# The shared expert of a MoE layer as token tiles between the routed experts

## The edit

The shared expert leaves the image steps. The second norm's output of all images is kept (`h2T` has eight parts now), and the shared expert runs as 16 tiles of 128 tokens, four ahead of the pairs and one after every second pair, through the same stages as a pair. Its hidden rows stay in `s_ht`; its down product, with plain `ws_d`, starts the accumulation of the last sums, so `gb` is applied there to both. The stages of a pair stand two turns apart instead of one, with four buffers. To make room the weight ring shrinks from 18 to 14 pairs (nine quads instead of seven are loaded while pairs run), the buffers of the last loads from six to five, and the attention residual is written in place.

```diff
-RING = 18
-YBUF = 6
+RING = 14
+YBUF = 5
 WBUF = 16
 OBUF = 14
 XBUF = 18
 AHEAD = 14
 QUADS = RING // 2
+TILES = B * NT
+LEAD = 4
 NBUF = 2
+EBUF = 4
...
+def expert_order():
+
+    items = [("tile", t) for t in range(LEAD)]
+    for q in range(PAIRS):
+        items.append(("pair", q))
+        t = LEAD + q // 2
+        if q % 2 and t < TILES:
+            items.append(("tile", t))
+    return items
+
+
+ORDER = expert_order()
+ITEMS = len(ORDER)
+AT = [n for n, (kind, _) in enumerate(ORDER) if kind == "pair"]
...
-        x2 = [sb(f"x2_{i}", [P, NT, C]) for i in range(2)]
...
-        h2T = sb("h2T", [P, KC, N])
+        h2T = sb("h2T", [P, B, KC, N])
...
-        s_exp = sb("s_exp", [F, N])
-        s_gu = s_exp
-        s_h = sb("s_h", [F, N])
+        s_h = sb("s_h", [F, 4, T])
+        s_ht = sb("s_ht", [F, TILES, T])
...
-        xt = [x2[0][:, i].rearrange("p (k r) -> p k r", k=KC) for i in range(NBUF)]
-        e_exp = [z1[:, i, 0:F] for i in range(NBUF)]
-        e_gu = [z2[:, i, 0:F] for i in range(NBUF)]
-        e_h = [sh_g[:, i, 0:F] for i in range(NBUF)]
-        e_ht = [s_h[:, 0:P], s_h[:, P:N]]
+        xt = [w_qkv[:].rearrange("p k n -> p (k n)")[:, C * i:C * i + C].rearrange("p (k r) -> p k r", k=KC) for i in range(EBUF)]
+        e_exp = [z1[:, i % 2, P * (i // 2):P * (i // 2) + F] for i in range(EBUF)]
+        e_gu = [z2[:, i % 2, P * (i // 2):P * (i // 2) + F] for i in range(EBUF)]
+        e_h = [sh_g[:, i % 2, P * (i // 2):P * (i // 2) + F] for i in range(EBUF)]
+        e_ht = [s_h[:, i] for i in range(EBUF)]
...
-            for q in range(-1, PAIRS + 2):
-                step(q)
+            for n in range(-2, ITEMS + 4):
+                step(n, item("pair", n + 2), item("pair", n), item("tile", n), item("pair", n - 2), item("tile", n - 2),
+                     item("pair", n - 4))
+
+        def item(kind, n):
+
+            return ORDER[n][1] if 0 <= n < ITEMS and ORDER[n][0] == kind else None
+
+        def quad_loads(slot):
+
+            return 48 * ((PAIRS // 2 - 1 - slot) // QUADS + 1)
...
-                load_quad(QUADS + k, k)
+                load_quad(QUADS + k, k % QUADS)
...
-            def gate_shared(b):
-
-                pool.wait_ge(S["ld_gb"], 16)
-                pool.wait_ge(S["ld_shared"], 80)
-                seen(pool, S["dn_done"], b - 1)
-                g.tensor_tensor(ws_gated[b % 2], ws_d[:], gb_all[0:F, b], ALU.mult).then_inc(S["ws_ready"], 1)
...
-            def tanh_shared(b):
-
-                act.wait_ge(S["gu_done"], b + 1)
-                seen(act, S["sg1"], b)
-                a.activation(s_exp[:], gate_bank(b)[0:F, 0:N], ACT.Tanh, scale=0.5).then_inc(S["sg_exp"], 1)
...
+            def expert_step(n, ahead, pair, tile, pair_h, tile_h, done):
+                if 0 <= n < ITEMS:
+
+                    act.wait_ge(S["gup"], n + 1)
+                    a.activation(e_exp[n % EBUF], e_gups[n % NBUF][:, 0:F], ACT.Tanh,
                                  scale=0.5).then_inc(S["ge_exp"], 1)
+                if 2 <= n < ITEMS + 2:
+
+                    m = n - 2
+                    act.wait_ge(S["htp"], m + 1)
+                    copy(e_ht[m % EBUF] if tile_h is None else s_ht[:, tile_h], e_hts[m % NBUF]).then_inc(S["ht_taken"], 1)
+                if done is not None:
+
+                    act.wait_ge(S["dnp"], done + 1)
+                    act.wait_ge(S["wcol_ready"], done + 1)
+                    seen(act, S[f"st_put{done % 2}"], 16 * ((done - OBUF) // 2 + 1))
+                    copy(e_out[done % OBUF], e_dn[done % NBUF], wcol[done % WBUF][:, 0:1]).then_inc(S["e_evac"], 1)
+
+            pair_steps(expert_step)
...
+                    last = v.scalar_tensor_tensor(out=x_all[:, NT * b + i], in0=ps_a[:, C * i:C * i + C], scalar=fac[:, i:i + 1],
...
-            def shared(b):
-
-                dve.wait_ge(S["sg_exp"], b + 1)
-                v.scalar_tensor_tensor(out=s_gu[:], in0=s_exp[:], scalar=1.0, in1=gate_bank(b)[0:F, 0:N], op0=ALU.add,
-                                       op1=ALU.mult).then_inc(S["sg1"], 1)
-                dve.wait_ge(S["sg1"], b + 1)
-                seen(dve, S["dn_done"], b)
-                v.scalar_tensor_tensor(out=s_h[:], in0=s_gu[:], scalar=0.5, in1=gate_bank(b)[0:F, N:2 * N], op0=ALU.mult,
-                                       op1=ALU.mult).then_inc(S["sh_ready"], 1)
-
-            def shared_out(b, par):
-
-                dve.wait_ge(S["dn_done"], b + 1)
-                v.tensor_tensor(pre[:, NT * b:NT * b + NT], shared_bank(b)[:, 0:NT * C].rearrange("p (i c) -> p i c", i=NT),
-                                x2[par][:], ALU.add).then_inc(S["pre_ready"], 1)
...
+            def expert_step(n, ahead, pair, tile, pair_h, tile_h, done):
+                if ahead is not None:
+
+                    dve.wait_ge(S["xtp"], ahead + 1)
+                    if ahead >= EBUF:
+                        dve.wait_ge(S["gup"], AT[ahead - EBUF] + 1)
+                    v.tensor_copy(xt[ahead % EBUF].rearrange("p k r -> p (k r)"), e_xt[ahead % NBUF]).then_inc(S["xt_taken"], 1)
+                if 0 <= n < ITEMS:
+
+                    bank, m = n % NBUF, n % EBUF
+                    dve.wait_ge(S["ge_exp"], n + 1)
+                    v.scalar_tensor_tensor(out=e_gu[m], in0=e_exp[m], scalar=1.0, in1=e_gups[bank][:, 0:F],
                                            op0=ALU.add, op1=ALU.mult).then_inc(S["silu_step"], 1)
+                    dve.wait_ge(S["silu_step"], n + 1)
+                    seen(dve, S["htp"], n + 1 - EBUF)
+                    v.scalar_tensor_tensor(out=e_h[m], in0=e_gu[m], scalar=0.5, in1=e_gups[bank][:, F:2 * F],
                                            op0=ALU.mult, op1=ALU.mult).then_inc(S["gh_ready"], 1)
+                if ahead is not None:
+
+                    x, w = ahead % XBUF, ahead % WBUF
+                    seen(dve, S["e_evac"], ahead + 1 - WBUF)
                     for half in range(2):
                         rows = slice(SLOTS * half, SLOTS * half + SLOTS)
+                        e = 2 * ahead + half
                         last = v.tensor_scalar(wcol[w][rows], xr[x][rows, C + e:C + e + 1], ROUTE_SCALE, None, ALU.mult)
                     last.then_inc(S["wcol_ready"], 1)
 
+            pair_steps(expert_step)
...
-            def gate_up(b):
-                if b == B - 1:
-                    pe.wait_ge(S["h2_ready"], B - 1)
-                for g_ in range(2):
-                    for k in range(KC):
-                        last = mm.matmul(gate_bank(b)[0:F, N * g_:N * g_ + N], ws_gu[:, k, g_], h2T[:, k],
-                                        start=(k == 0), stop=(k == KC - 1))
-                last.then_inc(S["gu_done"], 1)
-
-            def shared_down(b):
-                pe.wait_ge(S["sh_ready"], b + 1)
-                pe.wait_ge(S["ws_ready"], b + 1)
-                if b < B - 2:
-                    pe.wait_ge(S["state_ready"], b + 3)
-                else:
-                    pe.wait_ge(S["pre_ready"], B - 2)
-                    pe.wait_ge(S["f5"], B)
-                for i in range(NT):
-                    last = mm.matmul(shared_bank(b)[:, C * i:C * i + C], s_h[:, T * i:T * i + T], ws_gated[b % 2], start=True, stop=True)
-                last.then_inc(S["dn_done"], 1)
...
+            pe.wait_ge(S["ix_ready"], 2)
+            pe.wait_ge(S["h2_ready"], B)
+            pe.wait_ge(S["lg_exp"], B)
             pe.wait_ge(S["slots_ready"], B)
 
...
+            def expert_step(n, ahead, pair, tile, pair_h, tile_h, done):
+                if ahead is not None:
+                    pe.wait_ge(S[f"ld_xr{ahead % XBUF}"], 16 * (ahead // XBUF + 1))
+                    seen(pe, S["xt_taken"], ahead - 1)
                     for k in range(KC):
+                        last = mm.transpose(e_xt[ahead % NBUF][:, P * k:P * k + P], xr[ahead % XBUF][:, k:C:KC], ident[:])
                     last.then_inc(S["xtp"], 1)
+                if done is not None:
+                    slot = done % RING
+                    pe.wait_ge(S["ht_taken"], n - 3)
+                    seen(pe, S["e_evac"], done - 1)
+                    for half in range(2):
+                        rows = slice(SLOTS * half, SLOTS * half + SLOTS)
+                        last = mm.matmul(e_dn[done % NBUF][rows, :], e_ht[(n - 4) % EBUF][:, rows],
+                                         ed[:, slot // 2, 2 * (slot % 2) + half], start=True, stop=True)
+                    last.then_inc(S["dnp"], 1)
+                if 2 <= n < ITEMS + 2:
+                    m = n - 2
+                    pe.wait_ge(S["gh_ready"], m + 1)
+                    seen(pe, S["ht_taken"], m - 1)
+                    mm.transpose(e_hts[m % NBUF], e_h[m % EBUF], ident[:]).then_inc(S["htp"], 1)
+                if pair is not None:
+                    slot = pair % RING
+                    pe.wait_ge(S["xt_taken"], pair + 1)
 
                     if slot % 2 == 0:
```

(98 more changed lines are left out.)

24 lines of the change are left out of this document (1 added, 23 removed).

## What the kernel has to compute

```python
h = _layernorm(x) * (1 + ca) + sa
x = x + ga * _L0_attn_ref(h, ...)
h = _layernorm(x) * (1 + cb) + sb
x = x + gb * _L0_ffn_ref(h, ...)
...
# _L0_ffn_ref: 64 experts, 6 for each token, capacity 48, F = 96
router_logits = x @ gate_w
topk_w, topk_ids = _grouped_topk(router_logits, bias)
y = _routed_moe(x, topk_w, topk_ids, w_gate, w_up, w_down)
shared = silu(x @ ws_gate) * (x @ ws_up) @ ws_down
return y + shared
```

## The kernel as it stood

| what | value |
|---|---|
| device time, median of 3 | 385.86 us (384.32 to 385.97) |
| the profiled execution | 385.97 us, its span 384.2 us |
| busy: PE, DVE, ACT, POOL | 300.4, 231.0, 137.7, 126.7 us |
| chain that ended last | PE 44%, DMA 21%, DVE 17%, issue 7%, POOL 6% |
| granted TensorE clock, whole span | 0.86 |
| first gather issued | 232.03 us |
| last scatter landed | about 352 us |

### Profiler output for the unedited kernel

One profiled execution on the slowest core, in us unless ns is written; L12 is line 12 of the kernel. 1 busy time (PEld: TensorE's weight loads), 2 busy tenths in 40 slices (PEclk: granted clock), 3 DMA queues, 4 the chain that ended last, 5 costly groups with the idle time before them and its releaser, 6 DMA issues.

```text
span 384.2 us, 7091 instructions
## 1 busy us (share of the span) xinstructions
PE 300.4 (78%) x2496; PEld 217.2 (57%) x2496; DVE 231.0 (60%) x926; ACT 137.7 (36%) x376; POOL 126.7 (33%) x148
## 2 busy tenths in 40 slices
PE   3699899989899898998987627999479989300574
PEld 2585778868778686786866524555234444100453
DVE  3856475788698887968779874555222343000586
ACT  4423314315656535565356460344212332200000
POOL 6220041130311303012122006755557877663000
PEclk9999998989999999899999655899855685855699
DMA  5950549495193692521310002599994544545995
GB/s 155 346 200 0 172 81 242 161 209 167 41 245 121 166 241 56 153 72 52 109 38 2 34 35 76 123 277 273 255 261 81 89 84 67 56 52 110 414 407 199
DMA packets 51715, 56.88 MB, mean 148 GB/s; under 512 B 3949, under 2 KB 48088, under 8 KB 51680
## 3 DMA queue, kind: packets, MB, share of 16 engines
q1 hardware_dynamic: 34224, 36.37, 34.0%
q0 software_dynamic: 5632, 8.26, 12.4%
q10 hardware_dynamic: 11824, 11.80, 8.8%
HBM read 39.08 MB, written 17.34 MB: 147 GB/s over the span
## 4 chain that ended last, share of the span: by engine, by line
PE 44%; DMA 21%; DVE 17%; issue 7%; POOL 6%; ACT 4%; SPq 1%; POOLq 0%; DVEq 0%; ACTq 0%
DVE scm L879 8%; DMA egu<-y_dram 5%; PE ps_s L1327 5%; PE ps_a L1245 4%; PE ps_b L1254 4%; PE ps_c L1278 4%; DMA y_dram<-oT,y_ix 4%; PE ps_o L1348 3%; DMA y_dram<-osq,y_ix 3%; DMA y_dram<-k_eo,y_ix 3%; PE ps_s L1378 3%; PE ps_s L1494 3%; PE ps_s L1363 2%; PE ps_a L1266 2%; DMA scm<-h_dram,tok_ix 2%
## 5 line engine op out<-in xcount | busy, mean ns | idle before, releaser
L879 DVE TENSOR_TENSOR scm<-ps_s,decay 128x2048 f32<-128x2048 f32 x16 | 36.7, 2291 | 23.7 <-PE ps_s L1327 23.7
L1494 PE MATMUL ps_s<-egu,x 128*64 128x192 f32 x256 | 36.3, 415 | 0.0
L1520 PE MATMUL ps_a<-egu,ident 128*128 128x256 f32 x32 | 9.6, 452 | 31.1 <-DVE egu L1132 31.1
L570 ACT ACTIVATE h_both<-rise,place 128x128 bf16<-128x128 f32 x91 | 27.5, 402 | 4.3 <-DVE place L989 4.3
L444 POOL TENSOR_TENSOR w_gated<-w_proj,ga_row 128x512 f32<-128x512 f32 x8 | 10.2, 1274 | 53.7 <-PE ps_s L1327 34.6
L433 POOL TENSOR_TENSOR fac<-fin,half_exp 128x2 f32<-128x2 f32 x8 | 5.5, 689 | 67.8 <-DVE fin L854 67.8
L667 ACT ACTIVATE z<-ps_s 128x96 f32<-128x96 f32 x32 | 8.0, 250 | 54.9 <-PE ps_s L1494 54.9
L1132 DVE TENSOR_TENSOR egu<-egu 128x1024 f32<-128x1024 f32 x7 | 8.6, 1224 | 31.1 <-DMA egu<-y_dram 31.0
L1110 DVE SCALAR_TENSOR_TENSOR z<-z,ps_s 128x96 f32<-128x96 f32 x32 | 8.1, 254 | 30.0 <-ACT z L667 30.0
L1520 PEld LDWEIGHTS ps_a<-egu,ident 128*128 128x128 f32 x32 | 6.8, 224 | 33.7 <-issue 28.6
L1494 PEld LDWEIGHTS ps_s<-egu,x 128*64 128x64 f32 x256 | 19.9, 167 | 8.9 <-issue 4.5
(11 more groups left out here) (259 smaller groups left out, 748.9 us busy)
## 6 DMA issues: line engine op xcount, KB each, us to landing
y_dram<-y_zeros ACTq DMA_DIRECT2D x8, 1024.0 KB, 5.2
egu<-y_dram SPq DMA_DIRECT2D x16, 512.0 KB, 10.4
egu<-in_L_ffn_w_gate SPq DMA_DIRECT2D x16, 384.0 KB, 7.4
egu<-in_L_ffn_w_up SPq DMA_DIRECT2D x16, 384.0 KB, 8.7
ed<-in_L_ffn_w_down SPq DMA_DIRECT2D x16, 384.0 KB, 10.3
h_dram<-h2row SPq DMA_DIRECT2D x8, 320.0 KB, 2.4
pre<-in_L_attn_x SPq DMA_DIRECT2D x8, 256.0 KB, 6.2
out<-pre ACTq DMA_DIRECT2D x7, 256.0 KB, 6.1
```

Source lines behind the costliest of these rows:

```text
L570: last = a.activation(ramp[:, n], rise[:], ACT.Relu, bias=place[:, n // TOPK, n % TOPK:n % TOPK + 1])
L879: v.tensor_tensor(scm[:].rearrange("p r j q t -> p (r j q t)"), ps_s[:].rearrange("p r n -> p (r n)"), decay[:].rearrange("p r j q t -> p ...
L1494: last = mm.matmul(e_gups[n][rows].rearrange("p (g f) -> p g f", f=F), xt[n][:, k, rows], egu[:, slot // 2, :, 2 * (slot % 2) + half, k], ...
L1520: last = mm.matmul(ysum[b % 2][:, C * i:C * i + C], ident[:], y[:, i, j], start=(j == 0), stop=(j == 1))
```

## Timing with the edit

New time over old: 0.982, so faster.

The changed kernel took 384.57 us in the median of 12 executions (377.17 to 395.82), the kernel before, beside it, 385.91 us in 12 (383.19 to 392.96). A second job gave 387.38 us in 10 (375.58 to 395.30) against 386.55 us in 18 (380.68 to 390.52), with a ratio of 0.990 (0.982 to 0.998): there the median of all is not lower. The forecast was 367 us, 356 to 379.

What follows compares the result with a forecast made beforehand. TensorE was taken to set the time of the image steps, and the scatter-adds the end of the expert stage. The terms, 385.9 - 17 - 1 + 4 + 2 - 3 + 1, were given as 367 us, range 356 to 379.

Steps and rivals of the forecast that it cites:

- 18 us before the first gather: Image steps and serial stretch behind them: expert stage starts some 17 to 18 us earlier, 7 x 2.4 = 17 us plus 1 us.
- The gate and up product at the end of a step: Image steps, directly ahead of the next projection: counted in full, about 2.2 us a step with missing records, over seven steps.
- The down product, a quarter booked: Image steps, where TensorE then waits for the mask: costs 1.1 us a step, a quarter of it counted as gain.
- The last images' shared work: Serial stretch before the experts: shared work of the last two images leaves it, 1 us gained.
- The expert stage: Scatter-adds end it, not TensorE; most of the work of twelve tiles, 22 us on TensorE, hides in gaps.
- two more quads of weights: Expert stage: 2.4 MB more load there and hold scatters up, 4 us charged.
- pairs slowed by tiles: Expert stage: pairs slowed late by tiles, 2 us charged.
- stages two turns apart: Expert stage: a pair's stages two turns apart help only at the high clock, 3 us gained.
- The last sums: End of the kernel: a product each, hidden behind their loads, and one buffer less, 1 us lost.
- The rival, 391 us: Expert stage: TensorE at low clock throughout, pairs and tiles take 136 us; slower by over 0.5% was given 0.07.

## Afterwards

### Why the prediction was wrong

The main cause: the image steps gave less than half of what was booked for them. The forecast was 18 us before the first gather (17 in the steps, 1 in the router's stretch behind them). The shorter of two profiled executions, of 379.5 us, has the first gather 7.6 us earlier, at 224.4 us instead of 232.0; the longer one, of 389.0 us, has it 1.7 us later, at 233.8. Two things did it: the removed product was worth 10.4 us and not 17, and TensorE's clock fell more often in the steps, which took back about 3 us in the one execution and all of the gain in the other.

The sum of the prediction was also added up wrongly. 385.9 us less 17 and 1, plus 4 and 2, less 3, plus 1 is 371.9 us, and not 367. So 5 of the 19 us of gain that were forecast had no term behind them.

- **The gate and up product at the end of a step: the term was mis-sized twice.** It was booked at 2.2 us, worked out from 7.5 us of busy time over four steps with an allowance for missing records, and seven times. No record was missing: the window from 90 to 180 us held three of these products and the last two of eight records of a fourth, 26 in all, and one of the three ran at the low clock (2.94 us). In the chain of the kernel before the product is a piece of 1.73 us at the full clock, and the next projection stands behind it in six steps only, since behind the seventh the chain runs over ScalarE and the router instead. That makes 10.4 us. With this product alone left out of the kernel before, and the down product still in the wait for the mask, the first gather came 9.4 us earlier and the kernel took 373.7 us, a ratio of 0.971.
- **The down product, a quarter booked: it was worth nothing.** It lay in TensorE's wait for the second mask and is nowhere in the chain of the image steps; that wait grew from 3.9 to 7.7 us over four steps when it left. Put behind the wait in the kernel before, it made a step 0.53 us longer (23.58 against 23.05 us, both at clock 1.00).
- **The last images' shared work: 1 us booked, nothing gained.** From TensorE's last product of the last image step to the first gather it is 25.7 us before (206.34 to 232.03) and after (198.70 to 224.41). The chain there runs over ScalarE's ramps and the router on VectorE.
- **TensorE's clock in the image steps was not in the sum at all.** It is 1.00 between 120 and 150 us of the kernel before, and no term stood for a fall. In the changed kernel it is 0.92 to 0.98 in the steps of the better execution and 0.86 in five of the six measured steps of the other, where 23.6 to 24.2 us a step replaced the 21.3 us estimated for the full clock. A query projection of 1.73 us takes 3.41 us when it comes in a stretch at 1.2 GHz. Six steps took 133.3 us in one and 141.7 us in the other, 142.4 us before, with about 11, 37 and 10 us of them at 1.2 GHz. Of all 22 executions the nine under 381 us have a clock of 0.877 in the mean, the others 0.844. The two profiled executions differ by 9.4 us, and all of it lies before the first gather. So this is why the median of all executions hardly moved; that the other long executions lost their time in the same place is inferred from their clocks, as only one of them was profiled.
- **Why the clock falls there, as far as it was shown.** The change took work from TensorE on both sides of its waits. In the execution of 389.0 us TensorE stood idle for 1.9 to 2.3 us in each step's wait for the second mask, and at most 2 us behind each of these waits the clock fell, at 80.4, 104.2, 128.2, 152.0 and 175.8 us. With products of the old size put back into that wait, nine executions took 376.1 to 385.2 us, median 378.6, against a median of 387.4 us in ten of the changed kernel on the same chip. With the same products just behind the wait four took 379.3 to 406.3 us. But lengthening the wait in the kernel before, with the gate and up product kept, left the clock at 1.00 in four steps running. That points to both together, the longer wait and the missing product, as what brings the long executions; neither alone did it in the profiles taken. This is not shown: it rests on few executions of each kernel and one profile of each edited one. The Trainium skill, TensorE: Matmul & The Clock Gate, section "HAM oscillation — how this bites in real kernels", tells of a matmul kernel whose clock falls in each wait between short bursts, waits for DMA of about 3 to 5 us. The falls behind each wait in the rows agree in kind, but the waits here are of 2.3 us at most and TensorE is busy for nine tenths of a step. The Trainium skill, TensorE: Matmul & The Clock Gate, section "What's actually happening", says that the window of the activity monitor does not start anew with the kernel. That would give each execution another phase; the spread of 375.6 to 395.8 us is in accord with it, and no run here shows the phase itself.
- **The expert stage: forecast right in kind and near in size.** The scatters were expected to set its length and to hide most of the tile work, with 3 us lost net. First gather to last scatter went from 120.0 to 121.8 us, and to 121.0 us in the longer execution; with the shared expert left out altogether it was 119.8 us. Profiles of this stage differ by 2 to 3 us without any change to it, so at most about 2 us were lost. The clock there rose to 1.00 from 240 to 280 us (0.94 and 0.91 before) and to 0.91 from 280 to 300 us (0.50 before), and the gate and up product of a pair fell from 1.48 to 0.81 us, but the chain is made mostly of scatters. The terms of the 3 us, two more quads of weights, pairs slowed by tiles, and stages two turns apart, were not tried one by one.
- **The last sums: a loss of 1 us booked, none seen.** From the last scatter to the end it is 32.2 us before, and 31.6 and 32.5 us in the two executions after. The down products of 0.87 us an image stand on the chain where they are seen, and the loads end the stage as before.
- **The rival, 391 us, did not come by its mechanism.** It had TensorE at the low clock through the whole expert stage; the clock there was 0.86 in the better execution. Some executions did take 389 to 396 us, but in the one profiled it was the image steps that lost their clock.

The ledger for the execution of 379.5 us, against the profile before: 10.4 us of products gone, 1.4 us more lost to the clock in six steps (5.5 us over 6 x 21.3, against 4.1 us over 6 x 23.05), 1.3 us in the seventh (its projection took 3.03 us instead of 1.73), 0.1 us ahead of them, 1.8 us in the expert stage, 0.6 us back in the sums: 6.4 us, the difference of the spans, 384.2 and 377.8 us. The 21.3 us in it is an estimate, 23.05 less 1.73.

What stays open: with the wait for the mask filled, the clock still fell three times in five steps, about 1 us behind TensorE's short waits for the second norm, and a fill for those was not tried. Nor was the longer wait together with the missing product tried in the kernel before.

### What to carry to other kernels

Price a removed piece by its length in the chain of waits, not by its group's busy time, and count how often the chain passes through it: here 6 x 1.73 us and not 7 x 2.2. Add the terms up once more at the end. Where TensorE is busy for nine tenths of a step and pauses for the rest, look at the granted clock of every step before taking work out; work that sits in a wait can be free, as the down product was here, and may help to keep the clock up. And take more than one profile of such a kernel: two of the same program here differ by 9.5 us.

### What the hardware showed that was not expected

- The same program on the same core took 375.6 to 395.3 us in ten executions, and the longer ones had less granted clock: 0.878 to 0.892 in the four under 381 us, 0.831 to 0.849 in the six above 385 us.
- In the execution of 389.0 us the clock fell in each of five image steps, at most 2 us behind a wait of TensorE of 1.9 to 2.3 us. In the one of 379.5 us it fell three times in them, behind shorter waits.
- Two extra products of TensorE a step, about 1.1 us, went with a median of 378.6 us in nine executions, against 387.4 us in ten of the changed kernel, when they stood in a wait, and the fastest executions did not change (376.1 and 375.6 us).
- Moving a product out of a wait of the kernel before left the clock at 1.00; the same length of wait, 7.7 us over four steps, with the product at the end of the step gone went with 0.86 in one profile and 0.95 to 0.98 in another.
